# The reciprocal root of the last stage's layer norms: from a logarithm and an exponential on ScalarE to a power on GpSimd

**Trace summary.** The page is one execution under the profiler, slowest core; times in us unless marked ns, Lnnn a source line. Parts: engine busy times, 40 slices in busy tenths (PEclk is TensorE's granted clock), DMA queues, the critical chain, the costliest instruction groups (busy, mean ns, idle before and its releaser), DMA issues.

```text
span 319.9 us, 7252 instructions
## 1 busy us (share of the span) xinstructions
PE 261.1 (82%) x2802; PEld 139.8 (44%) x2802; DVE 221.4 (69%) x397; ACT 192.2 (60%) x364; POOL 116.3 (36%) x96
## 2 busy tenths in 40 slices
PE   0268999899999999978873899997999849976653
PEld 0131153445565655655653265643545424344311
DVE  2843866975777768699667596999768867295323
ACT  2551264666878888898873954557557346823291
POOL 9240140404040422581022583755796941400000
PEclk9999999999999999999999799998999998997758
DMA  3901011001113021433254500000000000012003
GB/s 73 257 34 66 26 41 67 3 0 68 41 59 100 3 99 33 127 75 64 42 103 85 95 2 2 0 4 0 3 5 2 0 0 2 2 21 47 0 0 66
DMA packets 29936, 13.75 MB, mean 43 GB/s; under 512 B 26320, under 2 KB 28496, under 8 KB 29904
## 3 DMA queue, kind: packets, MB, share of 16 engines
q1 hardware_dynamic: 28784, 13.05, 16.2%
q10 hardware_dynamic: 1120, 0.26, 0.4%
HBM read 3.96 MB, written 2.10 MB: 19 GB/s over the span
## 4 chain that ended last, share of the span: by engine, by line
PE 57%; DVE 19%; ACT 11%; issue 8%; SPq 2%; DMA 1%; DVEq 0%; ACTq 0%
PE bank L501 48%; PE bank L508 10%; DVE mix L1038 2%; DVE ln_s L755 2%; SPq L449 2%; DVE xhat L786 1%; DVE ln_v L771 1%; DMA x_tok<-x 1%; DVE ln_n L757 1%; DVE y_t L1069 1%; DVE cen L759 1%; DVE s_max L960 1%; DVE y_t L1059 1%; DVE x_tok L1064 1%; ACT ln_l L777 1%
## 5 line engine op out<-in xcount | busy, mean ns | idle before, releaser
L1402 POOL TENSOR_TENSOR a_msk<-dt_fin,c_sb 128x512 f32<-128x512 f32 x32 | 39.6, 1239 | 20.5 <-DVE dt_fin L877 9.4
L501 PE MATMUL bank<-xn_t,w_att 128*64 128x512 f32 x96 | 41.9, 968 | 2.1 <-DVE v_bd L921 1.7
L501 PE MATMUL bank<-k_bd,q_bd 128*128 128x256 f32 x128 | 36.1, 404 | 0.0
L1354 POOL TENSOR_TENSOR k_rot<-rot_cos,rot_swap 128x512 f32<-128x512 f32 x7 | 9.0, 1279 | 73.8 <-DMA rot_swap<-rot_sin 73.8
L501 PE MATMUL bank<-a_msk,c_sb 128*128 128x512 f32 x64 | 35.7, 641 | 0.0
L1038 DVE TENSOR_TENSOR mix<-dec,g_m 128x512 f32<-128x512 f32 x32 | 31.6, 993 | 2.2 <-ACT dec L1266 1.5
L960 DVE TENSOR_REDUCE s_max<-bank 128x8 f32<-128x512 f32 x32 | 21.9, 685 | 13.0 <-PE bank L501 13.0
L508 PE MATMUL bank<-c_sb,xhat 128*128 128x128 f32 x48 | 10.5, 355 | 24.7 <-DVE xhat L786 24.5
L1186 ACT ACTIVATE prob_t<-bank 128x512 f32<-128x512 f32 x32 | 19.0, 593 | 15.2 <-PE bank L508 15.2
L501 PEld LDWEIGHTS bank<-k_bd,q_bd 128*128 128x128 f32 x128 | 21.7, 189 | 11.8 <-issue 9.3
L508 PEld LDWEIGHTS bank<-c_sb,prob 128*128 128x128 f32 x128 | 14.0, 140 | 27.4 <-issue 23.9
(11 more groups left out here) (142 smaller groups left out, 560.5 us busy)
## 6 DMA issues: line engine op xcount, KB each, us to landing
rot_swap<-rot_sin SPq DMA_DIRECT2D x16, 256.0 KB, 2.4
attention_j_turned<-y_tok SPq DMA_DIRECT2D x8, 128.0 KB, 2.4
back<-attention_j_turned SPq DMA_DIRECT2D x16, 64.0 KB, 2.6
p_sb<-params SPq DMA_DIRECT2D x1, 1008.0 KB, 7.2
ut_a<-u SPq DMA_DIRECT2D x8, 126.0 KB, 2.7
ut_b<-u SPq DMA_DIRECT2D x8, 124.0 KB, 3.0
ut_b<-u SPq DMA_DIRECT2D x8, 122.0 KB, 3.1
out<-x_tok SPq DMA_DIRECT2D x10, 64.0 KB, 2.3
```

The source lines that it names most:

```text
L501: return pe.matmul(dst, lhsT, rhs, start=start, stop=stop, skip_group_check=True)
L1402: gp.tensor_tensor(a_msk[:, m % LAPS, :, :], deep(dt_fin[:, 0, SSM_H * m:SSM_H * (m + 1)], GRID), wide(cst("tri"), SSM_H), ALU.mult).then_ ...
```

**Timings so far.**

- time, median of 2 runs: 326.43 us (326.32 to 326.53)
- the profiled execution's own time: 322.5 us
- its span: 319.9 us
- granted TensorE clock, mean: 0.959
- busy: TensorE, VectorE, ScalarE, GpSimd: 261.1, 221.4, 192.2, 116.3 us
- chain that ended last, by engine: PE 57%, DVE 19%, ACT 11%, issue 8%

**Reference program.**

```python
def _layernorm(x, w, b):
    m = jnp.mean(x, axis=-1, keepdims=True)
    v = jnp.mean((x - m) ** 2, axis=-1, keepdims=True)
    return (x - m) * jax.lax.rsqrt(v + LN_EPS) * w + b

z1 = z + ff(mamba2(layernorm(z)))        # the state-space stage
out = z1 + fc2(gelu(fc1(layernorm(z1)))) # the layer norms that the change touches
```

**Change tried.** For the five layer norms of the last stage (numbers 8 to 12, `m >= 2 * CHUNKS`), ScalarE no longer computes Ln and Exp. GpSimd adds DIM * LN_EPS to the sum of squares and raises it to the power -0.5, in its own program, in the step in which the norm has its second half; VectorE's multiplication takes a factor of DIM ** 0.5 with it. The exponent is a column of a constant tile that held 0.0.

```diff
-            v.tensor_tensor(groups(xhat[:, m % 2, 0:w]), groups(cen[:, m % 2, 0:w]), deep(ln_r[:, m, 0:n], DIM), ALU.mult)\
-                .then_inc(ln_done, 1)
+            if m < 2 * CHUNKS:
+                v.tensor_tensor(groups(xhat[:, m % 2, 0:w]), groups(cen[:, m % 2, 0:w]), deep(ln_r[:, m, 0:n], DIM), ALU.mult)\
+                    .then_inc(ln_done, 1)
+            else:
+                v.scalar_tensor_tensor(groups(xhat[:, m % 2, 0:w]), groups(cen[:, m % 2, 0:w]), DIM ** 0.5,
+                                       deep(ln_r[:, m, 0:n], DIM), ALU.mult, ALU.mult).then_inc(ln_done, 1)
...
-            v.memset(eps_col[:, 2:3], 0.0).then_inc(eps_set, 1)
+            v.memset(eps_col[:, 2:3], -0.5).then_inc(eps_set, 1)
...
# ScalarE, end of step m
-                    if m == NORM_STEP[o] - 1:
-                        ln_scalar_b(a, 2 * CHUNKS + o)
...
# GpSimd, end of step m
+                for o in range(len(GROUPS)):
+                    if m == NORM_STEP[o] - 1:
+                        g = 2 * CHUNKS + o
+                        n = ln_tiles(g)[1] - ln_tiles(g)[0]
+                        gp.wait_ge(before, count)
+                        gp.wait_ge(ln_var, g + 1)
+                        gp.tensor_scalar(ln_l[:, g, 0:n], ln_v[:, g, 0:n], DIM * LN_EPS, None, ALU.add).then_inc(ln_log, 1)
+                        gp.wait_ge(ln_log, g + 1)
+                        gp.tensor_tensor(ln_r[:, g, 0:n], ln_l[:, g, 0:n], eps_col[:, 2:3].broadcast_to([P, n]), ALU.pow)\
+                            .then_inc(ln_rstd, 1)
+                        before, count = ln_rstd, g + 1
```

**Forecast.** No engine is full in the last stage; chains between engines that work in order set the time. +5.0 (norms 0 and 1) + 0.6 (norms 2 and 3) - 2.3 (norm 4) = +3.3 us: 329.7 us, 325 to 335.

**After the run.** Change in run time: +2.8%.

| | before | after |
|---|---|---|
| time, median | 324.53 us (10 runs) | 334.25 us (11 runs) |
| range | 323.39 to 327.29 us | 332.28 to 338.38 us |
| the profiled execution's own time | 322.5 us | 334.3 us |
| its span | 319.9 us | 332.5 us |
| granted TensorE clock, mean | 0.959 | 0.930 |

The ratio is 1.0281, with a 95% interval from 1.0243 to 1.0319: the change makes the kernel slower, by 9.1 us. The ratio compares the means of the fast runs, 334.03 with 324.91 us, and leaves out the one slow run of 338.38 us.

What follows compares the result with a forecast made beforehand.

Steps and rivals of the forecast that it cites:

- The lost lead: Norms 0 and 1: GpSimd waits for ln_v, delaying a_msk, product and turns; 2.6 us lost, then about 5 in all.
- the bad case: If the power on GpSimd takes 2 us, every norm pays and the time nears 337 us.
- The other side named: Idle time between steps 25 and 31 absorbs the delay, only the gain at norm 4 is left: 324.5 us.
- Norms 2 and 3: No a_msk behind norm 2; each of the two loses 0.3 us by a slower pair, +0.6 in the sum.
- The tail: Layer norm 4: table loads leave the path, VectorE's next operation starts near 308.5, not 310.9; gain 2.3 us.

**Why the prediction named the right wait and less than half of its cost.**

The change moves the reciprocal root of the last stage's five layer norms from a logarithm and an exponential on ScalarE to an addition and a power on GpSimd. The kernel became 2.81% slower (2.43 to 3.19%), 9.1 us. **The main cause is that GpSimd lost its lead:** in steps 24 and 26 it now waits for the sum of squares ln_v before it makes the masked input a_msk of the next step, and TensorE, in order, holds the turns (transpositions) of finished groups behind the product with it. With the same powers only placed at the end of step 28, the kernel took 2.0 us more than before (0.4 to 3.6; 5.3 in a first, wider timing of 2.9 to 7.7). With the wait alone, and the roots left on ScalarE, it took 6.6 us more (4.0 to 9.1). In the traces, moving the two roots takes the stretch from the residual of group 0 to the last residual from 73.1 us to 65.3 us; before it was 63.9. The slower root itself is the smaller part: 1.59 us at each of the two norms, 3.2 us, which stay when the roots are moved and are offset there by gains behind.

The prediction was 329.7 us, 325 to 335, with slower by over 2% at 0.15. The time, 334.25 us, lies in the range, near its top, but the rise of 9.1 us is nearly three times the forecast 3.3, and the outcome, 2.8% slower, is one that was given 0.15. That the time lies in the range is in part luck: the forecast was added to 326.43 us, the median of two runs. Ten runs have a median of 324.53, and from there the same sum and width would have given 327.8 us, 323.1 to 333.1.

- **The lost lead: right in kind, 5.0 us forecast, 11.8 us in the trace** (from ln_v of norm 0 to ln_v of norm 2: 26.42 before, 38.20 after). The forecast added, behind the end of ln_v, a root, an a_msk, a product, the sums and the turn, at both norms (by these terms its turn of norm 1 comes at 273.8 and not at the 273.9 given). The terms that were mis-sized:
  - The root was taken as 0.8 us. The power took 1.67 us for 128x8, the addition 0.25, and from the end of ln_v at 263.09 to the start of a_msk at 265.33 it was 2.24 us: 1.44 us more, at each of two norms. The prediction had named a power of 2 us as the bad case, with a time near 337, and gave no working for it; 1.2 us more at each of five norms makes at most 335.7. Not every norm paid, as the next points show.
  - The a_msk behind it was taken as 1.2 us and took about 1.56 us, with VectorE's xhat and mix beside it: about 0.36 us, twice. With the wait alone it started ahead of xhat and the product could start 1.10 us after it, but xhat then took 1.07 us in place of 0.69.
  - The product with a_msk was taken as 1.0 us. It took 2.08 us, since TensorE had been idle for 8.14 us and its granted clock had fallen from 1.00 to 0.50, 1.2 GHz; the sums and the turns behind it slowed as well. With TensorE kept busy by added products in both waits, that stretch was 2.7 us shorter; the kernel was 2.6 us faster, with intervals that just meet. The profile before had shown that cost, behind idle stretches of TensorE of 2.81 and 1.59 us, against 1.02 us at 256.30:

```profile
260.72 0.63 PE L508 MATMUL bank<-c_sb,y_t 128*128 128x128 f32 x4 [2.81 <-DVE y_t L1061]
...
262.94 1.09 PE L508 MATMUL bank<-c_sb,xhat 128*128 128x128 f32 x4 [1.59 <-DVE xhat L786]
...
263.82 1.91 PE L501 MATMUL bank<-a_msk,c_sb 128*128 128x512 f32 x2
```

  The prediction took the price at full clock for a place that its own argument made idle.
  - Together: 5.0 + 2.9 + 0.7 + 2.7 = 11.3 of the 11.8 us; the rest is not assigned.
- **The other side named, the lost lead absorbed by idle time up to step 31, did not come.** The 6.22 us lost by norm 1 grew to 11.78 by norm 2, in step 31. The 324.5 us given for it is no sum of the prediction's terms either: -2.3 us gives 324.1, and with the 0.6 of norms 2 and 3 it is 324.7.
- **Norms 2 and 3 were to lose 0.3 us each. Wrong for norm 2:** from its ln_v to the next it is 1.37 us less, though xhat waits 1.6 us longer. ScalarE's square of the next group stood in its queue behind Ln and Exp, and so behind ln_v. The timeline before, ScalarE and TensorE:

```profile
287.25 0.68 DVE L771 TENSOR_REDUCE ln_v<-sqr 128x8 f32<-128x512 f32 x1
287.96 0.30 ACT L777 ACTIVATE ln_l<-ln_v,eps_col 128x8 f32<-128x8 f32 x1 [2.30 <-DVE ln_v L771]
288.29 0.21 ACT L779 ACTIVATE ln_r<-ln_l 128x8 f32<-128x8 f32 x1
288.41 0.61 ACT L1314 ACTIVATE y_t<-y_g 128x512 f32<-128x512 f32 x1
...
289.17 1.24 PE L501 MATMUL bank<-y_t,c_sb 128*128 128x256 f32 x4 [1.98 <-ACT y_t L1314]
```

  and after:

```profile
298.93 0.62 ACT L1318 ACTIVATE y_t<-y_g 128x512 f32<-128x512 f32 x1
...
300.49 1.13 PE L501 MATMUL bank<-y_t,c_sb 128*128 128x256 f32 x4
300.62 0.68 DVE L771 TENSOR_REDUCE ln_v<-sqr 128x8 f32<-128x512 f32 x1
```

  The square now runs 1.7 us ahead of the start of ln_v instead of 1.2 us behind it, and the products follow it. That the freed queue is the reason is read from the two traces (the stretch is 12.81 us in the kernel with the later roots too, 12.94 with norms 2 to 4 changed, 14.18 before and 14.48 with norm 4 alone changed); no run changed the place of the square alone, so this cause is not shown. Norm 3 loses 0.94 us, more than forecast, by the power of 128x4, 1.04 us.
- **The tail: right in kind, 2.3 us forecast, 1.27 us in the trace.** The forecast had VectorE's next y_t start right behind the product of the Gelu of group 2, no longer behind the table loads between this Gelu and the next. (Its rows, 307.31 + 1.1 against 310.81, give 2.4 us.) Those loads are gone, as said; before, they stood here:

```profile
307.32 1.28 ACT L777 ACT_TABLE_LOAD   x1
307.45 2.90 PE L501 MATMUL bank<-back,p_sb 128*128 128x512 f32 x4 [2.66 <-ACT back L1294]
308.62 0.30 ACT L777 ACTIVATE ln_l<-ln_v,eps_col 128x4 f32<-128x4 f32 x1
308.93 1.28 ACT L779 ACT_TABLE_LOAD   x1
310.23 0.20 ACT L779 ACTIVATE ln_r<-ln_l 128x4 f32<-128x4 f32 x1
310.45 1.28 ACT L1294 ACT_TABLE_LOAD   x1
```

  With norm 4 alone changed the kernel was 0.64% faster (0.21 to 1.08%), 2.1 us. What the step missed is again the clock: the product behind the Gelu of group 2 was taken as 1.1 us, but y_t starts 2.2 us after that Gelu's end at 320.26, at this clock:

```profile
319.00:323.00 4.00, 2.60 (x4) 0.50 0.00 0
```

  The row at 307.45 had shown it before: it took 2.90 us for four matmuls, as the same four take now.
- **Not seen: 0.75 us come back ahead of norm 0.** While GpSimd made three a_msk in a row, VectorE beside it was slowed. The rows before and after, of ln_n and of the mix two operations on:

```profile
253.72 0.72 DVE L757 TENSOR_SCALAR ln_n<-ln_s 128x8 f32<-128x8 f32 x1
...
255.09 1.54 DVE L1038 TENSOR_TENSOR mix<-dec,g_m 128x512 f32<-128x512 f32 x1
```

```profile
256.06 0.17 DVE L757 TENSOR_SCALAR ln_n<-ln_s 128x8 f32<-128x8 f32 x1
...
256.88 0.69 DVE L1042 TENSOR_TENSOR mix<-dec,g_m 128x512 f32<-128x512 f32 x1
```

  With the roots placed later, GpSimd makes the three again, and the stretch from x_tok to ln_v is back at 8.53 us from 7.78; with the wait alone, where GpSimd stands as well, it is 7.78. The Trainium skill, "Perfetto Trace Analysis", Optimizing Scalar/DVE Operations, says that GpSimd and VectorE share an SBUF read port, so that moving work between them might not help; the trace agrees that they slow each other.

The balance by stretches (ahead of norm 0, norms 0 to 2, norm 2, norm 3, the tail, the end): -0.75 + 11.78 - 1.37 + 0.94 - 1.27 - 0.09 = +9.24 us, against the measured 9.1.

On the clock, the Trainium skill, "TensorE: Matmul & The Clock Gate", What's actually happening, says that "the default state is throttled, and activity releases the throttle". The trace agrees: 1.00 up to the wait, 0.50 in the product after it, and 1.00 through the same wait when it was filled with products.

**What to carry to other kernels.**

An operation that is moved to an engine with time to spare brings its wait along, and on an engine that works in order the wait holds back all that it used to do ahead. So ask first how far that engine is ahead at this place and what it makes for the others; put the moved operation behind the work that can be made early, up to the last place at which nothing waits in a circle. Moving only what gains is a choice too: the last norm alone on GpSimd was the one variant that was measurably faster than the kernel before, by 2.1 us, since there it takes table loads off the path and has no a_msk behind it. Where a forecast makes TensorE wait some microseconds, price what follows at the lower of its two clocks, from rows that stand behind such a wait in the profile before.

**What the runs showed of the hardware.**

- The power on GpSimd took 1.67 us for 128x8 and 1.04 us for 128x4 float32: 158 ns for each further column, and by an estimate from these two about 0.4 us fixed. An addition with a constant took 0.25 and 0.23 us. Ln and Exp on ScalarE took 0.30 and 0.21 us for 128x8 with their table in place.
- A table load of ScalarE took 1.28 us, and the next activation started 1.30 us after the load's start (1.28 at 307.32, Ln at 308.62 in the kernel before). The Trainium skill, "ScalarE: Activation LUTs", What ACT_TABLE_LOAD costs, gives 1283 ns for the load, which the trace shows, and a drain that makes it about 2.66 us for a switch, which it doesn't show: two loads with Ln and Exp took 3.1 us in all. The measurement decides.
- GpSimd's own a_msk took 1.05 us alone and 1.56 us beside VectorE's float32 operations of 128x512, and VectorE's ln_n of 128x8 0.17 us alone and 0.72 us beside a_msk.
